# Expert tiles of a decoder layer: the first matrix copied to a fixed buffer and loaded as the stationary operand

## The chip, the cores and the metric

One core of a Trainium2 chip runs the whole kernel. The metric is the time of one execution on the device in microseconds (us). The engines are named PE (TensorE, matmuls), PEld (TensorE's loads of the stationary operand, which overlap its matmuls), DVE (VectorE), ACT (ScalarE), POOL (GpSimd) and SP (SyncE). A trailing q, as in DVEq or PEldq, is the instruction stream of an engine: register operations, waits and loads of registers, which are not counted as busy.

## The reference

A decoder layer on 128 sequences of 64 tokens, 128 features, all in float32: self attention and cross attention (16 heads each), then a layer of eight experts with capacity routing. Only the experts are touched here. With xt the 8192 tokens:

```python
xt = layernorm(x).reshape(T, D)                 # T = 8192, D = 128
probs = softmax(xt @ Wg)                        # 8 experts
...                                             # tok2exp: one expert a token, its top 1024 first
weights = take_along_axis(probs, tok2exp[:, None], axis=1)[:, 0]
for e in range(8):
    gate = where(tok2exp == e, weights, 0.0)
    h = gelu(xt @ W1[e]) @ W2[e]                # W1[e] is 128x256, W2[e] is 256x128
    out = out + gate[:, None] * h
```

The result is x + out.

## The kernel before, in words

Three blocks of code run one after the other: self attention, cross attention, and `routing_and_experts`. The third first finds each token's expert and its place in a list sorted by expert (until about 837 us of the profile), then GpSimd scatters the 64 tiles of rows to `sorted_rows` in DRAM by 64 indirect DMAs (L1121), and then the tile stage runs over NT = 71 tiles of 128 sorted rows. Each tile belongs to one expert. Which one is known only at run time: `m.tile_weights` holds, for each tile, the offset of its expert's matrix, and it has to be loaded into a register of the engine that uses it (`value_load`).

Each engine has its own program for the tile stage, with the order of its work written out by hand as a software pipeline, and semaphores in between:

- SyncE loads tile n's rows into `row`, a ring of 12 (L1106), as soon as the scatter that last used this place has landed.
- VectorE makes `xn` = (row - mean) * rstd (L1333); five iterations later `orow` = y * weight + row (L1340); and three iterations later it copies the turned h from PSUM to `ht` (L1346).
- TensorE turns `xn` (L1166, a transpose), computes h = x W1 with the turned x stationary and W1 moving, 256 columns (L1177), turns the activated h in two halves (L1183), and computes y = h W2 in two accumulated halves (L1171). In iteration n these belong to the tiles n, n-1, n-2 and n-4. At the end of the iteration it loads tile n's register (L1186).
- ScalarE copies the turned x from PSUM to `xt` (L1206) and applies the gelu to h of the tile before, 128x256 from PSUM to `hs` (L1211).
- GpSimd scatters `orow` to the output by an indirect DMA, one a tile (L1126).

A float32 matmul appears in the profile as two MATMUL instructions, and each has a LDWEIGHTS.

```python
            for n in range(NT):
                c = n % RING
                pool.wait_ge(o_ready, n + 1)
                nc.gpsimd.indirect_dma_start(out, ...)
```

The buffers `xn`, `xt`, `hs`, `ht` and all PSUM banks of the stage are double. `wait(eng, sem, value)` is `wait_ge` where the value is above zero. Below, every function that the diff touches.

Of the kernel before, what the change touches and what calls it, by code (L numbers as in the profile page):

```python
# [10 lines left out]
ACT = mybir.ActivationFunctionType  # L11
AX = mybir.AxisListType

P = 128
# [11 lines left out]
E, FF = 8, 256  # L26
TILES = B * T // P
CAP = B * T // E
NT = TILES + E - 1
# [13 lines left out]
def known(v):  # L43

    return isinstance(v, int)


def wait(eng, sem, value):

    if not known(value) or value > 0:  # L50
        eng.wait_ge(sem, value)
# [953 lines left out]
def routing_and_experts(nc, a, m, out):  # L1005


    with ExitStack() as stack:
        s = Memory(nc)
# [6 lines left out]
            s.sem(n) for n in ("probs_done", "thr_done", "rows_done", "slots_done", "scattered"))  # L1016
        tiles_done = s.sem("tiles_done")
        w_loaded, xn_ready, xt_ready, xt_copied = (s.sem("e_" + n) for n in ("w_loaded", "xn_ready", "xt_ready", "xt_copied"))
        h_ready, gelu_ready, turned, ht_copied = (s.sem("e_" + n) for n in ("h_ready", "gelu_ready", "turned", "ht_copied"))
        y_ready, o_ready = s.sem("e_y_ready"), s.sem("e_o_ready")  # L1020
        row_loaded = [s.sem(f"row_loaded{i}") for i in range(RING)]
        out_scattered = [s.sem(f"out_scattered{i}") for i in range(RING)]
        banks = [s.ps(f"bank{i}", [P, 512]) for i in range(8)]
# [1 line left out]
        ps_n = banks[1]  # L1025
        ps_w, ps_s = (banks[i][:, :].rearrange("p (e t) -> p e t", e=E) for i in (2, 3))
        px = [banks[i][:, 0:P] for i in (0, 1)]
        ph = [banks[i][:, 0:FF] for i in (2, 3)]
        pg = [banks[i][:, 0:2 * P].rearrange("p (f n) -> p f n", f=2) for i in (4, 5)]
        py = [banks[i][:, 0:D] for i in (6, 7)]  # L1030
        w1 = s.sb("w1", [P, E, FF])
        w2 = s.sb("w2", [P, E, 2, D])
        row = s.sb("row", [P, RING, ROW])
        xn = s.sb("e_xn", [P, 2, D])
        xt = s.sb("e_xt", [P, 2, P])
        hs = s.sb("hs", [P, 2, FF])
        ht = s.sb("ht", [P, 2, 2, P])
        orow = s.sb("orow", [P, RING, D])
        lg = m.lg
# [91 lines left out]
        @block.tensor  # L1131
        def _(pe):
            pe.wait_ge(tables, 16 * 4)

            def count(i):
                pe.wait_ge(counts_ready, i + 1)
                pe.wait_ge(third_counted, i + 1)
                nc.tensor.matmul(ps_c[:, 0, 0:3], sameh[:, :], cntx[:, 0:3], start=True, stop=False)  # L1138
                nc.tensor.matmul(ps_c[:, 0, 2:3], sameh[:, :], cntx[:, 3:4], start=False, stop=True).then_inc(counted, 1)
            for i in range(ROUNDS):  # L1140
                count(i)

            pe.wait_ge(thr_done, 1)
            nc.tensor.transpose(ps_n[:, 0:P], thr_rows[:, :], m.ident[:, :]).then_inc(thr_back, 1)
            pe.wait_ge(counts_ready, ROUNDS + 1)
            nc.tensor.matmul(ps_c[:, 0, 0:E], m.ones[:, :], cnt[:, :], start=True, stop=True).then_inc(counted, 1)

            pe.wait_ge(counts_ready, ROUNDS + 2)
            rows = tierow[:, :, :].rearrange("p e h -> p (e h)")
            nc.tensor.matmul(ps_c[:, 0, :], m.beforeb[:, :], rows, start=True, stop=True)  # L1150
            nc.tensor.matmul(ps_c[:, 1, :], m.onesb[:, :], rows, start=True, stop=True).then_inc(counted, 1)

            pe.wait_ge(hot_ready, 1)
            nc.tensor.matmul(ps_w[:, :, :], m.beforeb[:, :], hotb[:, :, :], start=True, stop=True).then_inc(counted_hot, 1)
            nc.tensor.matmul(ps_s[:, :, :], m.onesb[:, :], hotb[:, :, :], start=True, stop=True).then_inc(counted_hot, 1)

            pe.wait_ge(w_loaded, 32)
            pe.wait_ge(tiles_done, 1)
            weights = {}
            w1_flat = w1[:, :, :].rearrange("p e n -> p (e n)")  # L1160
            w2_flat = w2[:, :, :, :].rearrange("p e f n -> p (e f n)")

            for n in range(NT + 4):
                if n < NT:
                    pe.wait_ge(xn_ready, n + 1)
                    nc.tensor.transpose(px[n % 2], xn[:, n % 2, :], m.ident[:, :]).then_inc(xt_ready, 1)  # L1166
                i = n - 4
                if i >= 0:
                    pe.wait_ge(ht_copied, i + 1)
                    for f in range(2):  # L1170
                        last = nc.tensor.matmul(py[i % 2], ht[:, i % 2, f, :],  # L1171
                                                w2_flat[:, D * f:][:, bass.ds(weights[i], D)], start=(f == 0), stop=(f == 1))
                    last.then_inc(y_ready, 1)
                i = n - 1
                if 0 <= i < NT:
                    pe.wait_ge(xt_copied, i + 1)
                    nc.tensor.matmul(ph[i % 2], xt[:, i % 2, :], w1_flat[:, bass.ds(weights[i], FF)],  # L1177
                                     start=True, stop=True).then_inc(h_ready, 1)
                i = n - 2
                if 0 <= i < NT:  # L1180
                    pe.wait_ge(gelu_ready, i + 1)
                    for f in range(2):
                        last = nc.tensor.transpose(pg[i % 2][:, f, :], hs[:, i % 2, P * f:P * f + P], m.ident[:, :])  # L1183
                    last.then_inc(turned, 1)
                if n < NT:
                    weights[n] = pe.value_load(m.tile_weights[0:1, n:n + 1], min_val=0, max_val=(E - 1) * FF)  # L1186

        @block.scalar
        def _(act):
            act.wait_ge(shifted_logits, 1)  # L1190
            nc.scalar.activation(lg[:, :, :], lg[:, :, :], ACT.Exp).then_inc(exp_ready, 1)

            for i in range(ROUNDS):
                act.wait_ge(third_found, i + 1)
                if i:
                    act.wait_ge(third_counted, i)
                with nc.allow_low_precision(reason=EXACT):
                    nc.scalar.activation(hita[:, :], hitp[:, :], ACT.Copy, accum_out=cntx[:, 3:4]).then_inc(third_counted, 1)

            act.wait_ge(third_counted, ROUNDS)  # L1200
            nc.scalar.activation(hita[:, 0:1], hitp[:, 0:1], ACT.Gelu)
            for n in range(NT + 1):
                if n < NT:
                    act.wait_ge(xt_ready, n + 1)
                    wait(act, h_ready, n - 1)
                    nc.scalar.activation(xt[:, n % 2, :], px[n % 2], ACT.Copy).then_inc(xt_copied, 1)  # L1206
                i = n - 1
                if i >= 0:
                    act.wait_ge(h_ready, i + 1)
                    wait(act, turned, i - 1)  # L1210
                    nc.scalar.activation(hs[:, i % 2, :], ph[i % 2], ACT.Gelu).then_inc(gelu_ready, 1)  # L1211

        @block.vector
        def _(dve):
            done = [0]

            def then(ins):

                done[0] += 1
                ins.then_inc(step, 1)  # L1220
                dve.wait_ge(step, done[0])
# [102 lines left out]
                                         ends[:, :].unsqueeze(1).broadcast_to([P, NT, E]), ALU.is_ge))  # L1324
            then(nc.vector.tensor_reduce(tile_e[:, :], past[:, :, :], AX.X, ALU.add))
            nc.vector.tensor_scalar(m.tile_weights[:, :], tile_e[:, :], float(E - 1), float(FF), ALU.min, ALU.mult).then_inc(tiles_done, 1)

            for n in range(NT + 5):
                if n < NT:
                    c = n % RING  # L1330
                    dve.wait_ge(row_loaded[c], 16 * (n // RING + 1))
                    wait(dve, xt_ready, n - 1)
                    nc.vector.tensor_scalar(xn[:, n % 2, :], row[:, c, 0:D], row[:, c, MEAN:MEAN + 1], row[:, c, RSTD:RSTD + 1],  # L1333
                                            ALU.subtract, ALU.mult).then_inc(xn_ready, 1)
                i = n - 5
                if i >= 0:
                    at = i % RING
                    dve.wait_ge(y_ready, i + 1)
                    wait(dve, out_scattered[at], 16 * (i // RING))
                    nc.vector.scalar_tensor_tensor(out=orow[:, at, :], in0=py[i % 2], scalar=row[:, at, WEIGHT:WEIGHT + 1],  # L1340
                                                   in1=row[:, at, 0:D], op0=ALU.mult, op1=ALU.add).then_inc(o_ready, 1)
                i = n - 3
                if 0 <= i < NT:
                    dve.wait_ge(turned, i + 1)
                    wait(dve, y_ready, i - 1)
                    nc.vector.tensor_copy(ht[:, i % 2, :, :], pg[i % 2]).then_inc(ht_copied, 1)  # L1346


def decoder_layer(nc, a, out):
    m = Memory(nc)  # L1350
    sorted_rows = nc.dram_tensor("sorted_rows", (NT * P, ROW), F32, kind="Internal").ap()
    with m.ctx:
# [40 lines left out]
        attention(nc, a, m, True)  # L1393
        att.close()
        routing_and_experts(nc, a, m, out)
        m.ctx = keep

# [55 lines left out]
```

## Time and profile before

| | |
|---|---|
| median of the three timed executions | 1029.75 us (1028.71 to 1030.11) |
| the profiled execution's own time | 1030.21 us |
| its span, first to last instruction | 1028.4 us |
| mean granted TensorE clock over the span | 0.886 |
| busy over the span: PE, DVE, ACT, POOL | 77%, 69%, 46%, 41% |
| tile stage, 919 us to the end: PE, DVE, ACT, POOL busy | 90.4, 68.2, 43.8, 70.0 us |

The busy shares are means over stages that have different limits; what a change in the tile stage is worth has to be read from that stage. Times in timelines are microseconds from the start of the span. A busy PE is not PE at its peak, since matmuls overlap.

### The profile page before, as it was taken

What the parts mean: (1) busy time and instruction counts of PE and PEld (TensorE: products, weight loads), DVE (VectorE), ACT (ScalarE), POOL (GpSimd) and SP (SyncE); (2) the same over time, 40 slices, a digit from 0 to 9 for tenths busy, and PEclk for the clock granted to TensorE, in tenths of its full rate; (3) what the DMA queues carried; (4) which work ended last, traced back from release to release, by engine and by line L of the source; (5) the groups of instructions that cost most, each with busy time, mean ns of one, the idle gap of its engine ahead of it and who ended that gap; (6) DMA issues with size and microseconds to landing.
All of it is one profiled execution on the core that took longest, in us unless ns stands there. A gap on an engine that the chain in (4) does not pass through costs nothing. (4 is left out here: it accounts for less than half of the span.)

```text
span 1028.4 us, 20846 instructions
## 1 busy us (share of the span) xinstructions
PE 790.5 (77%) x6660; PEld 595.7 (58%) x6692; DVE 706.6 (69%) x1596; ACT 469.7 (46%) x896; POOL 420.9 (41%) x660
## 2 busy tenths in 40 slices
PE   4999999999999767999999999999510000019994
PEld 2677667666767545777777777777410000009884
DVE  4788788888878555788888888877358850007773
ACT  3655565556555324665666666675211100004441
POOL 5321231122120255555555444532212137756775
PEclk9999999999999968999999999999755555559997
DMA  4800000000000364000001000000020001123331
GB/s 133 199 22 11 10 10 20 10 10 20 1 1 1 62 95 80 22 12 22 21 20 41 20 20 20 10 1 2 1 98 0 0 21 53 53 68 86 103 101 41
DMA packets 49575, 39.17 MB, mean 38 GB/s; under 512 B 7779, under 2 KB 42981, under 8 KB 49265
## 3 DMA queue, kind: packets, MB, share of 16 engines
q1 hardware_dynamic: 44912, 29.83, 12.1%
q0 software_dynamic: 4320, 8.53, 2.5%
q8 instruction: 29, 0.48, 0.2%
q10 hardware_dynamic: 288, 0.13, 0.1%
q14 instruction: 26, 0.20, 0.1%
HBM read 20.69 MB, written 13.78 MB: 34 GB/s over the span
## 5 line engine op out<-in xcount | busy, mean ns | idle before, releaser
L899 DVE TENSOR_REDUCE self_mx<-self_sc 128x16 f32<-128x1024 f32 x64 | 78.4, 1225 | 31.6 <-PE self_sc L497 31.1
L373 POOL TENSOR_SCALAR kx<-self_kt,gmask,bkg 128x512 f32<-128x512 f32 x32 | 24.4, 772 | 173.6 <-ACT self_kt L742 173.6
L1166 PE MATMUL bank<-consts,e_xn 128*128 128x128 f32 x71 | 20.7, 292 | 93.9 <-DVE e_xn L1333 93.9
L790 ACT ACTIVATE cross_pts<-cross_pt 128x512 f32<-128x512 f32 x128 | 69.1, 590 | 48.8 <-PE cross_pt L512 48.7
L790 ACT ACTIVATE self_pts<-self_pt 128x512 f32<-128x512 f32 x128 | 69.0, 591 | 42.7 <-PE self_pt L512 42.3
L1333 DVE TENSOR_SCALAR e_xn<-row 128x128 f32<-128x128 f32 x71 | 26.0, 367 | 87.3 <-DMA row<-sorted_rows 86.7
L899 DVE TENSOR_REDUCE cross_mx<-cross_sc 128x16 f32<-128x1024 f32 x64 | 78.4, 1225 | 9.6 <-PE cross_sc L497 5.5
L1126 POOL DMA_INDIRECT out_dram<-orow,row x71 | 70.0, 986 | 32.2 <-DVE orow L1340 17.9
L906 DVE TENSOR_TENSOR self_sh<-self_sc,self_mx 128x1024 f32<-128x1024 f32 x64 | 78.4, 1225 | 6.9
L906 DVE TENSOR_TENSOR cross_sh<-cross_sc,cross_mx 128x1024 f32<-128x1024 f32 x64 | 78.2, 1223 | 4.7
L1121 POOL DMA_INDIRECT sorted_rows<-rows,slots x64 | 62.0, 969 | 47.4 <-DVE slots L1320 28.2
L1206 ACT ACTIVATE e_xt<-bank 128x128 f32<-128x128 f32 x71 | 19.7, 278 | 114.9 <-PE bank L1166 114.9
L512 PE MATMUL cross_pt<-consts,cross_sh 128*128 128x128 f32 x512 | 68.0, 276 | 4.5 <-DVE cross_c L927 3.1
L512 PEld LDWEIGHTS cross_pt<-consts,cross_sh 128*128 128x128 f32 x512 | 57.9, 142 | 22.6 <-issue 22.2
L547 PE MATMUL cross_pv<-cross_pts,vb 128*36 128x128 f32 x1024 | 69.0, 277 | 0.0
L547 PE MATMUL self_pv<-self_pts,vb 128*36 128x128 f32 x1024 | 68.5, 276 | 0.1
L512 PE MATMUL self_pt<-consts,self_sh 128*128 128x128 f32 x512 | 67.1, 274 | 1.8 <-DVE ctx L927 1.4
L512 PEld LDWEIGHTS self_pt<-consts,self_sh 128*128 128x128 f32 x512 | 57.4, 140 | 16.8 <-issue 16.7
L497 PE MATMUL cross_sc<-kx,qx 64*128 64x256 f32 x512 | 66.6, 380 | 0.0
L497 PE MATMUL self_sc<-kx,qx 64*128 64x256 f32 x512 | 66.6, 380 | 0.0
L1166 PEld LDWEIGHTS bank<-consts,e_xn 128*128 128x128 f32 x71 | 10.2, 144 | 96.7 <-issue 92.9
L727 ACT ACTIVATE qx<-cross_job,bqs 32x512 f32<-32x512 f32 x62 | 42.2, 681 | 52.2 <-PE cross_job L572 51.0
(232 smaller groups left out, 1959.5 us busy)
## 6 DMA issues: line engine op xcount, KB each, us to landing
sorted_rows<-pad SPq DMA_DIRECT2D x1, 4686.0 KB, 23.0
row<-sorted_rows SPq DMA_DIRECT2D x71, 66.0 KB, 1.9
self_xin<-x_tiles_dram SPq DMA_DIRECT2D x16, 256.0 KB, 2.8
cross_xin<-x_rows_dram SPq DMA_DIRECT2D x16, 256.0 KB, 2.8
ctxt<-ctx SPq DMA_DIRECT2D x62, 64.0 KB, 2.4
cross_ct<-ctx_turned_dram SPq DMA_DIRECT2D x11, 256.0 KB, 2.5
w<-w_dram SPq DMA_DIRECT2D x2, 1024.0 KB, 6.2
early<-ctx_turned_dram SPq DMA_DIRECT2D x5, 256.0 KB, 7.2
```

The source lines that it names most:

```text
L373: nc.gpsimd.tensor_scalar(m.kx[:, fu, :, g, :], keys_of(f).rearrange("p (b k) -> p b k", b=UB), m.gmask[:, g:g + 1], m.bkg[:, n_att, g:g + ...
L497: last = nc.tensor.matmul(sc[c % 2][:, jj, :, b, :], m.qx[r, u, 2 * c + b, :, :], m.kx[r, u, 2 * c + b, :, :], start=False, stop=(b == 1))
L512: last = nc.tensor.transpose(pt[:, jj, g, :], sh[:, c % 2, G * jj + g, :], m.ident[:, :])
L547: last = nc.tensor.matmul(pv[64 * jj:64 * jj + 4 * OW, g, :], m.vb[:, u, c, 2 * g + jj, :, :, :].rearrange("p b c w -> p (b c w)"), pts[:, ...
L727: nc.scalar.activation(m.qx[r, fu, :, c % 2, :], job[r, :].rearrange("p (b q) -> p b q", b=UB), ACT.Identity, bias=m.bqs[r, n_att:n_att + ...
L790: nc.scalar.activation(pts[:, c % 2, jj, :, :], pt[:, jj, :, :], ACT.Exp).then_inc(exp_ready, 1)
L899: nc.vector.tensor_reduce(mx[:, c % 2, :], scores_of(c), AX.X, ALU.max).then_inc(max_ready, 1)
L906: nc.vector.tensor_tensor(sh[:, c % 2, :, :].rearrange("p h (b k) -> p (h b) k", b=2), scores_of(c), mx[:, c % 2, :].unsqueeze(2).broadcas ...
L1121: nc.gpsimd.indirect_dma_start(m.sorted, bass.IndirectOffsetOnAxis(ap=slots[:, t:t + 1], axis=0), m.rows[:, t // UT, t % UT, :], None).the ...
L1126: nc.gpsimd.indirect_dma_start(out, bass.IndirectOffsetOnAxis(ap=row[:, c, INDEX:ROW].bitcast(I32), axis=0), orow[:, c, :], None, bounds_c ...
L1166: nc.tensor.transpose(px[n % 2], xn[:, n % 2, :], m.ident[:, :]).then_inc(xt_ready, 1)
L1333: nc.vector.tensor_scalar(xn[:, n % 2, :], row[:, c, 0:D], row[:, c, MEAN:MEAN + 1], row[:, c, RSTD:RSTD + 1], ALU.subtract, ALU.mult).the ...
```

## The change

The first matrix of the tile's expert is copied by VectorE from `w1` to a small double buffer `w1t` at a fixed address, for which VectorE loads the tile's register itself. TensorE then takes `w1t` as the stationary operand, in two halves of 128 columns, and the turned x as the moving one. h comes out turned, 128 hidden features by 128 tokens for each half. The gelu writes it directly to `ht`, and the two transposes, the PSUM banks `pg`, the buffer `hs` and the copy of L1346 are gone. On TensorE, the second product moves from tile n-4 to tile n-2 and behind the first product, with a wait for `o_ready` added. On VectorE, `orow` moves from tile n-5 to n-3. The copy of tile n waits until the first product of tile n-2 is done.

```diff
-        pg = [banks[i][:, 0:2 * P].rearrange("p (f n) -> p f n", f=2) for i in (4, 5)]
+        ph = [banks[i][:, 0:2 * P].rearrange("p (f n) -> p f n", f=2) for i in (2, 3)]
-        hs = s.sb("hs", [P, 2, FF])
+        w1t = s.sb("w1t", [P, 2, FF])
 TensorE
-            for n in range(NT + 4):
+            for n in range(NT + 2):
                 if n < NT:
                     pe.wait_ge(xn_ready, n + 1)
                     nc.tensor.transpose(px[n % 2], xn[:, n % 2, :], m.ident[:, :]).then_inc(xt_ready, 1)
-                i = n - 4
+                i = n - 1
+                if 0 <= i < NT:
+                    pe.wait_ge(w1_copied, i + 1)
+                    pe.wait_ge(xt_copied, i + 1)
+                    for f in range(2):
+                        last = nc.tensor.matmul(ph[i % 2][:, f, :], w1t[:, i % 2, P * f:P * f + P], xt[:, i % 2, :],
+                                                start=True, stop=True)
+                    last.then_inc(h_ready, 1)
+                i = n - 2
                 if i >= 0:
-                    pe.wait_ge(ht_copied, i + 1)
+                    pe.wait_ge(gelu_ready, i + 1)
+                    wait(pe, o_ready, i - 1)
                     for f in range(2):
                         last = nc.tensor.matmul(py[i % 2], ht[:, i % 2, f, :],
                                                 w2_flat[:, D * f:][:, bass.ds(weights[i], D)], start=(f == 0), stop=(f == 1))
                     last.then_inc(y_ready, 1)
-                i = n - 1
-                if 0 <= i < NT:
-                    pe.wait_ge(xt_copied, i + 1)
-                    nc.tensor.matmul(ph[i % 2], xt[:, i % 2, :], w1_flat[:, bass.ds(weights[i], FF)],
-                                     start=True, stop=True).then_inc(h_ready, 1)
-                i = n - 2
-                if 0 <= i < NT:
-                    pe.wait_ge(gelu_ready, i + 1)
-                    for f in range(2):
-                        last = nc.tensor.transpose(pg[i % 2][:, f, :], hs[:, i % 2, P * f:P * f + P], m.ident[:, :])
-                    last.then_inc(turned, 1)
                 if n < NT:
                     weights[n] = pe.value_load(m.tile_weights[0:1, n:n + 1], min_val=0, max_val=(E - 1) * FF)
 ScalarE
                     act.wait_ge(h_ready, i + 1)
-                    wait(act, turned, i - 1)
-                    nc.scalar.activation(hs[:, i % 2, :], ph[i % 2], ACT.Gelu).then_inc(gelu_ready, 1)
+                    wait(act, y_ready, i - 1)
+                    nc.scalar.activation(ht[:, i % 2, :, :], ph[i % 2], ACT.Gelu).then_inc(gelu_ready, 1)
 VectorE
-            for n in range(NT + 5):
+            for n in range(NT + 3):
                 if n < NT:
+                    weight = dve.value_load(m.tile_weights[0:1, n:n + 1], min_val=0, max_val=(E - 1) * FF)
+                    wait(dve, h_ready, n - 1)
+                    nc.vector.tensor_copy(w1t[:, n % 2, :], w1_flat[:, bass.ds(weight, FF)]).then_inc(w1_copied, 1)
                     c = n % RING
                     dve.wait_ge(row_loaded[c], 16 * (n // RING + 1))
                     wait(dve, xt_ready, n - 1)
                     nc.vector.tensor_scalar(xn[:, n % 2, :], ...).then_inc(xn_ready, 1)
-                i = n - 5
+                i = n - 3
                 if i >= 0:
                     at = i % RING
                     dve.wait_ge(y_ready, i + 1)
                     wait(dve, out_scattered[at], 16 * (i // RING))
                     nc.vector.scalar_tensor_tensor(out=orow[:, at, :], ...).then_inc(o_ready, 1)
-                i = n - 3
-                if 0 <= i < NT:
-                    dve.wait_ge(turned, i + 1)
-                    wait(dve, y_ready, i - 1)
-                    nc.vector.tensor_copy(ht[:, i % 2, :, :], pg[i % 2]).then_inc(ht_copied, 1)
```

Ahead of VectorE's loop there are now waits for the loaded matrices and for its own `tiles_done`.

## Rows read from the trace of the kernel before

**Rows 1.** Groups of instructions, 919 to 1029 us; count, busy us, mean ns, idle before.
```profile
L1126 POOL DMA_INDIRECT out_dram<-orow,row x71 | 70.0, 986 | 32.2 <-DVE orow L1340 17.9 <-issue 14.3
...
L1211 ACT ACTIVATE hs<-bank 128x256 f32<-128x256 f32 x71 | 27.3, 385 | 43.1 <-PE bank L1177 43.1
L1333 DVE TENSOR_SCALAR e_xn<-row 128x128 f32<-128x128 f32 x71 | 26.0, 367 | 87.3 <-DMA row<-sorted_rows 86.7 <-PE bank L1166 0.5
```
**Rows 2.** Timeline of POOL, first and last output scatter: start us, us.
```profile
929.43 0.99 POOL L1126 DMA_INDIRECT out_dram<-orow,row  x1 [10.88 <-DVE orow L1340]
...
1019.78 0.98 POOL L1126 DMA_INDIRECT out_dram<-orow,row  x1 [0.30 <-issue]
```
**Rows 3.** Timeline of DVE and PE, one tile of the steady stretch.
```profile
961.58 0.61 PE L1171 MATMUL bank<-w,ht 128*128 x4
961.67 0.42 DVE L1346 COPY ht<-bank 128x256 f32<-128x256 f32 x1 [0.30 <-PE bank L1183]
...
962.02 0.34 DVE L1333 TENSOR_SCALAR e_xn<-row 128x128 f32<-128x128 f32 x1
962.03 0.60 PE L1177 MATMUL bank<-w,e_xt 128*128 x2
...
962.27 0.35 DVE L1340 SCALAR_TENSOR_TENSOR orow<-bank,row 128x128 f32<-128x128 f32 x1
962.47 0.38 PE L1183 MATMUL bank<-consts,hs 128*128 128x128 f32 x2
...
962.68 0.27 PE L1166 MATMUL bank<-consts,e_xn 128*128 128x128 f32 x1
...
962.88 0.43 DVE L1346 COPY ht<-bank 128x256 f32<-128x256 f32 x1 [0.27 <-PE bank L1183]
```
**Rows 4.** Timeline where the ring ran out of rows and PE idled.
```profile
970.15 0.35 DVE L1333 TENSOR_SCALAR e_xn<-row 128x128 f32<-128x128 f32 x1 [0.77 <-DMA row<-sorted_rows]
...
970.56 0.33 PE L1166 MATMUL bank<-consts,e_xn 128*128 128x128 f32 x1 [0.42 <-DVE e_xn L1333]
...
970.72 0.61 PE L1171 MATMUL bank<-w,ht 128*128 x4
```
**Rows 5.** Timeline, start and end of the tile stage.
```profile
921.72 0.35 DVE L1333 TENSOR_SCALAR e_xn<-row 128x128 f32<-128x128 f32 x1 [82.91 <-DMA row<-sorted_rows]
...
925.92 1.06 PE L1177 MATMUL bank<-w,e_xt 128*128 x2
...
928.22 0.35 DVE L1340 SCALAR_TENSOR_TENSOR orow<-bank,row 128x128 f32<-128x128 f32 x1
...
1014.80 0.35 DVE L1340 SCALAR_TENSOR_TENSOR orow<-bank,row 128x128 f32<-128x128 f32 x1 [0.36 <-PE bank L1171]
```
**Rows 6.** Groups by shape, VectorE, whole span: conversions within SBUF.
```profile
L1302 DVE CAST hotb<-hot 128x512 bf16<-128x512 f32 x1 | 0.4, 428 | 0.0
...
L173 DVE CAST beforeb<-consts 128x128 bf16<-128x128 f32 x1 | 0.2, 163 | 0.0
```
**Rows 7.** Lines L1186 and L1171, 960.5 to 961.7: ns min/median/max, start.
```profile
L1186 PEldq TENSOR_LOAD <-tile_weights x1: 301/301/301, 960.6 to 960.6; - x1
...
L1171 PEldq ALU_OP  x1: 32/32/32, 961.3 to 961.3; - x1
```
**Rows 8.** Line L51 over the whole span, VectorE's stream.
```profile
L51 DVEq ALU_OP  x204: 40/40/50, 61.4 to 672.9; - x102
```
**Rows 9.** Timeline, a scatter and a long `xn`.
```profile
979.75 0.98 POOL L1126 DMA_INDIRECT out_dram<-orow,row  x1 [0.30 <-DVE orow L1340]
...
980.17 0.61 DVE L1333 TENSOR_SCALAR e_xn<-row 128x128 f32<-128x128 f32 x1
```
**Rows 10.** Windows: length, busy PE, PEld, DVE, ACT, POOL, granted clock, DMA.
```profile
925.00:928.00 3.00, 3.00 (x14) 2.50 (x13) 1.23 (x4) 1.34 (x5) 0.00 (x0) 0.54 0.34 85
928.00:935.00 7.00, 7.00 (x54) 6.40 (x53) 5.26 (x18) 3.36 (x11) 4.35 (x5) 1.00 0.18 56
...
712.70:716.10 3.40, 2.29 (x26) 1.91 (x27) 2.69 (x3) 1.68 (x3) 3.10 (x8) 1.00 0.00 0
```

More of the change, by code:

```diff
@@ L1018, in routing_and_experts @@
         w_loaded, xn_ready, xt_ready, xt_copied = (s.sem("e_" + n) for n in ("w_loaded", "xn_ready", "xt_ready", "xt_copied"))
-        h_ready, gelu_ready, turned, ht_copied = (s.sem("e_" + n) for n in ("h_ready", "gelu_ready", "turned", "ht_copied"))
+        h_ready, gelu_ready, w1_copied = (s.sem("e_" + n) for n in ("h_ready", "gelu_ready", "w1_copied"))
         y_ready, o_ready = s.sem("e_y_ready"), s.sem("e_o_ready")
@@ L1027, in routing_and_experts @@
         px = [banks[i][:, 0:P] for i in (0, 1)]
-        ph = [banks[i][:, 0:FF] for i in (2, 3)]
-        pg = [banks[i][:, 0:2 * P].rearrange("p (f n) -> p f n", f=2) for i in (4, 5)]
+        ph = [banks[i][:, 0:2 * P].rearrange("p (f n) -> p f n", f=2) for i in (2, 3)]
         py = [banks[i][:, 0:D] for i in (6, 7)]
@@ L1159, in _ @@
             weights = {}
-            w1_flat = w1[:, :, :].rearrange("p e n -> p (e n)")
             w2_flat = w2[:, :, :, :].rearrange("p e f n -> p (e f n)")
-            for n in range(NT + 4):
+            for n in range(NT + 2):
                 if n < NT:
@@ L1326, in _ @@
             nc.vector.tensor_scalar(m.tile_weights[:, :], tile_e[:, :], float(E - 1), float(FF), ALU.min, ALU.mult).then_inc(tiles_done, 1)
-            for n in range(NT + 5):
+            dve.wait_ge(w_loaded, 32)
+            dve.wait_ge(tiles_done, 1)
+            w1_flat = w1[:, :, :].rearrange("p e n -> p (e n)")
+            for n in range(NT + 3):
                 if n < NT:
+                    weight = dve.value_load(m.tile_weights[0:1, n:n + 1], min_val=0, max_val=(E - 1) * FF)
+                    wait(dve, h_ready, n - 1)
+                    nc.vector.tensor_copy(w1t[:, n % 2, :], w1_flat[:, bass.ds(weight, FF)]).then_inc(w1_copied, 1)
                     c = n % RING
```

## The prediction

> **What bounds the kernel now.** The page comes first: in its 40 slices the last four are the tile stage, after 83 us in which VectorE had nothing to do. The diff touches only that stage, 919 us to the end, so everything before it is taken as it is. The groups of that stage come next [rows 1]. GpSimd's output scatter (L1126) has the telling idle column: 32.2 us, of which 10.88 stand before the first one [rows 2]. What is left is 21.3 us over 70 scatters, 0.30 us each, the gap that the last one has too, with work waiting. The first and the last of the 71 show the same from the other side [rows 2]: 929.43 to 1019.78 is 90.35 us for 70 steps, 1.291 us a tile, without one hole. GpSimd sets the end.
>
> The other engines run a little faster than that. One tile of the steady stretch [rows 3]: the copy to `ht` starts at 961.67 and again at 962.88, 1.21 us a tile. TensorE does that with no gap; its shares start to start are 0.45 (L1171), 0.44 (L1177), 0.21 (L1183) and the 0.11 left for the transpose of L1166. What they gain on GpSimd is stored in the ring of 12: the last `orow` is made at 1014.80, its scatter starts at 1019.78, 4.98 us later, against 1.21 us for the first tile (928.22 to 929.43) [rows 2, 5]. So 3.77 us of slack, and 0.08 us a tile, is all that VectorE and TensorE may lose before the end moves.
>
> **What the change removes.** TensorE's two transposes (L1183): 0.21 us a tile, to 1.00. VectorE's copy of 0.42 us from PSUM (L1346) [rows 3]. The pipeline is two steps shorter. The activation keeps its 256 columns and its 0.385 us [rows 1]. The first matrix product stays at four passes of 128 columns where it was two of 256, about 0.45 us. None of this is on GpSimd, so by itself it brings only an earlier first scatter.
>
> **What it adds.** Per tile on VectorE a register load and a copy of 128x256 from SBUF to SBUF; on TensorE a wait for that copy and for `o_ready`; and an order. VectorE works strictly in order: load register, copy(n), `xn`(n), `orow`(n-3). Copy(n) waits until product n-2 has read its half of `w1t`. TensorE's order is transpose(n), product(n-1), second product(n-2), and transpose(n) waits for `xn`(n). Put together, copy(n) → `xn`(n) → transpose(n) → product(n-1) → copy(n+1): a ring that must be walked once per tile, with nothing in parallel. In the kernel before, `xn`(n) needed only transpose(n-2), and nothing ahead of it waited for a product. Behind the waiting copy stand `xn`(n) and `orow`(n-3), so TensorE and GpSimd wait for it too. The other new waits ask for things done about a tile earlier (`w1_copied`, `o_ready` on TensorE, `y_ready` on ScalarE) and are costed at nothing; if one were late, it would add its lateness to the same ring. I cost the new ring.
>
> 1. Copy start to `xn` start. The `ht` copy of 0.42 us lets the next start after 0.34 (961.67 to 962.02) [rows 3], its duration less 0.08. The new copy is not in the trace. Nearest rows, both SBUF to SBUF, from fp32: 128 columns 0.163, 512 columns 0.428 [rows 6]; on the line between them 256 columns take 0.25. Above it is bounded by the PSUM copy's 0.42, below by 0.163. I take 0.25, so 0.17 for this step (0.08 to 0.34).
> 2. `xn` start to transpose start: 970.15 to 970.56, where TensorE stood idle for it [rows 4]; 0.40 for an `xn` of the usual 0.34.
> 3. Transpose start to the first matmul behind it from rest: 970.56 to 970.72, 0.16 [rows 4].
> 4. Four passes from first start to last end: 0.61 [rows 4], and 0.03 from the last end to VectorE's next start (962.47+0.38 to 962.88) [rows 3].
>
> Sum 0.17 + 0.40 + 0.16 + 0.61 + 0.03 = 1.37 us a tile, above GpSimd's 1.29.
>
> The register load gives a second ring on VectorE's instruction stream. TensorE has the same load before: it begins at 960.6 and the next instruction at 961.3, 0.67 us, plus about 0.1 for the address [rows 7]. VectorE's stream is slower at such things, 40 ns [rows 8] where TensorE's takes 32 [rows 7] for one register operation, a factor 1.25; so 0.79 (unscaled) to 0.98 (scaled, with the dispatch). It can only start once `orow`(n-3) has been dispatched, 0.25 after `xn` (962.02 to 962.27) [rows 3]. Ring: 0.25 + 0.98 + 0.17 = 1.40 (low end 1.21). A third runs over two tiles: `xn` → transpose → product → second product → `orow` two tiles on → register load → copy → `xn`: 0.40 + 0.16 + 0.45 + 0.61 + 0.03 + 0.98 + 0.17 = 2.80, again 1.40. If the address arithmetic of the copy comes behind its wait for the product, the first ring gains 0.15 and is 1.52. Three loops at 1.37 to 1.40, and a chance of 1.52: I take 1.42 us a tile.
>
> **VectorE's copy and GpSimd's descriptors.** `xn`, SBUF to SBUF, takes 0.61 instead of 0.34 when it starts about 0.42 us into a scatter, and ends just after it (980.17, scatter at 979.75) [rows 9]; its mean is 367 ns for that reason [rows 1]. The scatters keep their 1.291 us through all of it. So GpSimd holds VectorE up, not the other way. In the new loop GpSimd would follow `orow` by 1.21 us, which puts its sensitive stretch where VectorE loads the register; no cost is charged, 0.27 us a tile at most if the phases fall badly. The Trainium skill (SBUF — State Buffer, "SBUF: two separate sides") says the opposite as well: a two-port VectorE operation, such as an fp32 copy within SBUF, shuts GpSimd out while it writes descriptors. By that rule GpSimd could slow, which is rival C; the trace shows only the half in which VectorE waits. The same skill (VectorE: DVE Perf Modes, "The TRN2 errata") has (58 + columns/2)/0.96 for such a copy, 0.19 us as an estimate where I use 0.25; with it the sum below would be some 4 us lower.
>
> **The clock.** It rises from 1.2 to 2.4 GHz between the windows of 925 to 928 and 928 to 935, TensorE being busy throughout the first [rows 10]. At half clock the ring is 0.17 + 0.45 + 0.21 + 1.06 + 0.04 = 1.93 us (1.06 is L1177's group at 925.92 [rows 5]; the small ones are the steps above, stretched), and TensorE's own work 2.0, so it is as busy as before and should warm as before. Later it is at 1.00 of 1.42 us. [...]
>
> **The sum.** `xn`(0) stays at 921.72 [rows 5]: register load and first copy fall into the wait for the row. The second costs a register load (about 1.1), the next three the half-clock ring or part of it: `xn`(4) at 928.4. 66 tiles × 1.42 = 93.7, `xn`(70) at 1022.1. Drain: 0.40 to the transpose, 0.16 + 0.45 + 0.45 for it and the two products ahead, 0.61 + 0.03 for product 70, 0.39 + 0.05 for the activation, 0.61 + 0.03 for the last: 3.2, `orow`(70) at 1025.3. Its scatter 1.21 later, at 1026.5, for there is no backlog; then as before 8.6 us to the end (1019.78 to 1028.4). Span 1035.1, 6.7 us longer. The profiled execution took 1030.21, 0.46 above the median of the three timed ones, 1029.75; so 1036.9 in a profile and 1036.5 as a median. Each 0.01 us a tile is 0.66 us.
>
> **Rivals.**
> A, the other side: GpSimd stays the bound. It decides at 1.29 us a tile. Then only the fill counts: at half clock the first `orow` would be some 0.85 us earlier (927.4 against 928.22), giving 1028.9. For it: VectorE's busy time falls, TensorE's too, and the rings exceed 1.29 by 0.08 to 0.13 only. Against: all three rings must be over-costed, and the first is almost wholly made of rows. To gain 2 us the fill would have to more than double its gain.
> B: the register load on VectorE also waits for the engine to be empty. Then it starts 0.35 later, 0.60 after `xn`: 0.60 + 1.00 + 0.17 = 1.77, 1059.6. TensorE's load does not do that: at 960.6 its matmuls go on [rows 3, 7]. The Trainium skill's `tensor_load` floor of about 600 ns (DMA: Bandwidth & Descriptors, "Latency and other measured facts") would put 0.3 on mine, 1.70 and 1055; the load measured here took 0.3 in the stage before.
> C: the copy shuts GpSimd out for its length: 1.29 + 0.25 = 1.54 a scatter, 1028.9 + 70 × 0.25 = 1046.4. Against it: `xn` never did that.
> D: the gaps let the clock fall to 1.2 GHz: 1.97 a tile, about 1073.
>
> **How the numbers follow.** The loop between 1.33 and 1.60 us, 1030.6 to 1048.4: 0.66, with 1036.5 in it. A 0.15, B 0.10, C 0.06, D 0.03. The range leaves out D, most of B and the faster edge of A: 1029 to 1050; the likeliest case's own is 1030.6 to 1045 (1.33 to 1.55). A measurement of this kernel tells 0.2% (2.06 us) from no change: under 1027.7 is faster, up to 1031.8 (a loop under 1.35) the same. Faster 0.05, same 0.17 (0.12 of A, 0.05 of the loop's low end), slower 0.78.
>
> **What would show it.** Profile after: scatters 1.42 us apart, each released by `orow`, idle gaps above 0.30; `xn` no longer waiting for rows of the ring (no stall like that of 970); TensorE idle some 0.4 us a tile ahead of L1166, released by `xn`; VectorE idle ahead of the copy, released by the product or by its own stream; the copy 0.25 us; clock 1.00 from 928. Wrong would be a scatter step of 1.291 (A), a register load of well over 0.4 us or one that starts only at `orow`'s end (B), scatters longer than 0.99 us (C).

## The result, and the profile after

The changed kernel takes 1047.08 us (median of 4 runs, 1045.79 to 1047.68), the kernel before 1029.3 us in the same comparison: a ratio of 1.0166, 95% interval 1.0153 to 1.0179. The change makes it 1.7% slower, 17.8 us. The forecast was 1036.5 us, 6.75 us above the median it started from; the direction held, the size was well under half of what came.

The profiled execution took 1045.79 us with a span of 1044.0 us. First the groups of instructions of the tile stage, as in [rows 1]: count, busy us, mean ns, idle time before.

```profile
L1125 POOL DMA_INDIRECT out_dram<-orow,row x71 | 74.7, 1052 | 43.6 <-issue 29.7 <-DVE orow L1342 13.8
...
L1335 DVE TENSOR_SCALAR e_xn<-row 128x128 f32<-128x128 f32 x71 | 24.4, 344 | 81.5 <-DMA row<-sorted_rows 81.3 <-issue 0.2
L1164 PE MATMUL bank<-consts,e_xn 128*128 128x128 f32 x71 | 24.0, 338 | 112.8 <-DVE e_xn L1335 112.8
L1331 DVE COPY w1t<-w 128x256 f32 x70 | 20.8, 296 | 51.6 <-PE bank L1170 51.2 <-issue 0.4
```

Two new idle columns stand out. VectorE waits 51 us ahead of its copy for the first product (L1170), and TensorE now waits ahead of the transpose (L1164) for `xn`: 113 us, of which some 92 lie before its first transpose in both kernels. That leaves 21 us in the stage, where the kernel before had 2 (its column has 93.9 us). GpSimd is idle 43.6 us instead of 32.2. Its first and last scatters, against [rows 2]:

```profile
928.20 0.99 POOL L1125 DMA_INDIRECT out_dram<-orow,row  x1 [10.15 <-DVE orow L1342]
...
1035.36 0.98 POOL L1125 DMA_INDIRECT out_dram<-orow,row  x1 [0.30 <-issue]
```

107.16 us for 70 steps, 1.531 us a tile, where it was 1.291. The first came 1.2 us earlier, the last 15.6 us later. One tile of the steady stretch, against [rows 3] (timeline of VectorE, TensorE and GpSimd, start and length in us):

```profile
985.33 0.30 DVE L1331 COPY w1t<-w 128x256 f32 x1 [0.71 <-PE bank L1170]
985.41 1.07 POOL L1125 DMA_INDIRECT out_dram<-orow,row  x1 [0.46 <-issue]
985.54 0.34 DVE L1335 TENSOR_SCALAR e_xn<-row 128x128 f32<-128x128 f32 x1
985.80 0.34 DVE L1342 SCALAR_TENSOR_TENSOR orow<-bank,row 128x128 f32<-128x128 f32 x1
...
985.94 0.33 PE L1164 MATMUL bank<-consts,e_xn 128*128 128x128 f32 x1 [0.29 <-DVE e_xn L1335]
...
986.10 0.62 PE L1170 MATMUL bank<-e_xt,w1t 128*128 128x128 f32 x4
...
986.56 0.61 PE L1178 MATMUL bank<-w,ht 128*128 x4
...
986.85 0.29 DVE L1331 COPY w1t<-w 128x256 f32 x1 [0.71 <-PE bank L1170]
```

From one copy to the next it is 1.52 us: 0.21 to `xn`, 0.40 to the transpose, 0.16 to the product, 0.62 for it, and 0.13 to the next copy. The chain of waits (what released each instruction, followed back) names the same ring, and in it the piece between product and copy that the forecast left out (here one turn of it):

```profile
985.54 0.35 DVE e_xn L1335
985.89 0.04 issue
985.94 0.33 PE bank L1164
986.26 0.47 PE bank L1170 x4
986.73 0.03 issue
986.76 0.05 DVEq L1331
986.81 0.05 issue
986.85 0.06 DVE w1t L1331
```

`DVEq L1331` is VectorE's stream forming the address of the copy. It comes after the product, not during it. The load of the register lies elsewhere (VectorE's stream, ns and start):

```profile
L1329 DVEq TENSOR_LOAD <-tile_weights x1: 301/301/301, 985.7 to 985.7; - x1
L1329 DVEq FUSED_REGOPS  x1: 190/190/190, 986.0 to 986.0; - x1
L1329 DVEq SEQ_ASSERT  x1: 23/23/23, 986.3 to 986.3; - x1
```

It is over at 986.3, some 0.4 us before the product is. The clock, against [rows 10]: 0.50 from 925 to 929.7 and 1.00 from 929.8, so it rose about 2 us later than in the kernel before. The columns are the length of the stretch, busy us of PE, PEld, DVE, ACT and POOL, the clock, the DMA share and GB/s.

```profile
925.00:929.70 4.70, 4.70 (x22) 4.34 (x22) 1.80 (x6) 1.61 (x5) 0.99 (x1) 0.50 0.19 40
929.80:935.00 5.20, 4.28 (x34) 3.65 (x32) 2.65 (x10) 2.26 (x7) 3.23 (x4) 1.00 0.23 62
...
1020.00:1030.00 10.00, 8.24 (x63) 6.99 (x61) 5.11 (x20) 4.58 (x14) 6.81 (x8) 1.00 0.17 51
```

### The profile page after: what moved, and what is told of

It reads as the page before. It is cut to its first block and busy times, and to the rows that moved or that the text cites. A ratio compares the mean times of both kernels' runs of the same rounds, so it can differ in the third digit from the quotient of the medians.

```text
span 1044.0 us, 21163 instructions
## 1 busy us (share of the span) xinstructions
PE 790.7 (76%) x6692; PEld 590.5 (57%) x6692; DVE 697.0 (67%) x1596; ACT 472.1 (45%) x896; POOL 424.2 (41%) x660
## 5 line engine op out<-in xcount | busy, mean ns | idle before, releaser
L1164 PE MATMUL bank<-consts,e_xn 128*128 128x128 f32 x71 | 24.0, 338 | 112.8 <-DVE e_xn L1335 112.8
L1125 POOL DMA_INDIRECT out_dram<-orow,row x71 | 74.7, 1052 | 43.6 <-issue 29.7
L1164 PEld LDWEIGHTS bank<-consts,e_xn 128*128 128x128 f32 x71 | 10.0, 141 | 127.2 <-issue 92.6
```

Of the source, the lines that this page charges most:

```text
L1125: nc.gpsimd.indirect_dma_start(out, bass.IndirectOffsetOnAxis(ap=row[:, c, INDEX:ROW].bitcast(I32), axis=0), orow[:, c, :], None, bounds_c ...
```

## The experiments

All but one, the last, start from the changed kernel. Where a run leaves part of the work out, its expectation says which. Each time stands beside the kernel before on the same chip (its medians were 1030.68 us beside three places, `xn` ahead of the copy, one load and the removal alone; 1029.77 beside both edits together, half of the copy, the product first and the idle copy; 1029.4 beside the fixed address and the copy on ScalarE). The theory under test is the ring; its rivals are the register load, VectorE's work as such, and scatters stretched by the copies.

**Three places for the copied matrix.**

```diff
-        w1t = s.sb("w1t", [P, 2, FF])
+        w1t = s.sb("w1t", [P, 3, FF])
-                    wait(dve, h_ready, n - 1)
+                    wait(dve, h_ready, n - 2)
```
(and n % 3, i % 3 for its places)

> w1t has three places instead of two, so the copy of tile n waits for the first product of tile n-3, which is done a whole tile earlier. Nothing else is changed. If the one-tile ring copy, xn, transpose, product, copy sets the 1.52 us a tile, it is opened: the copy starts as soon as VectorE's stream has loaded the register and formed the address. The next loop then decides, the two-tile one over the second product and orow, about 1.33 us by the rows of the changed kernel, or GpSimd with scatters of 1.07 + 0.30 = 1.37 us: 1035 to 1038 us. If the register load on VectorE's stream sets the pace, 1.52 us stays and the time is that of the changed kernel, 1047 us. If GpSimd's scatters, slowed by the copies, set it, 1047 us as well.

Measured: 1032.4 us, ratio 1.0022 (1.0012 to 1.0033). It is 1.7 us above the kernel before on its chip, so one more buffer gives back 16 of the 17.8 us, more than the 1035 to 1038 us expected. The register load was still done 71 times, so it did not set the 1.52 us. The timeline of VectorE shows the loop that is next:

```profile
984.88 0.34 DVE L1335 TENSOR_SCALAR e_xn<-row 128x128 f32<-128x128 f32 x1
985.18 0.35 DVE L1342 SCALAR_TENSOR_TENSOR orow<-bank,row 128x128 f32<-128x128 f32 x1
985.99 0.29 DVE L1331 COPY w1t<-w 128x256 f32 x1 [0.46 <-issue]
986.20 0.34 DVE L1335 TENSOR_SCALAR e_xn<-row 128x128 f32<-128x128 f32 x1
986.55 0.35 DVE L1342 SCALAR_TENSOR_TENSOR orow<-bank,row 128x128 f32<-128x128 f32 x1
987.31 0.29 DVE L1331 COPY w1t<-w 128x256 f32 x1 [0.41 <-issue]
```

1.32 us in the tile shown: 0.21 from the copy to `xn`, 0.35 to `orow`, 0.76 to the next copy, which now waits for nothing but its own stream ("issue"). This is the loop over the register load that the forecast had put at 1.40 us; the chain of waits here runs through `xn`, `orow`, the load (L1329) and the address (L1331), tile after tile, and not through the two-tile loop that the expectation named.

**`xn` ahead of the copy.**

```diff
                 if n < NT:
-                    weight = dve.value_load(...)
-                    wait(dve, h_ready, n - 1)
-                    nc.vector.tensor_copy(w1t[:, n % 2, :], ...)
                     ...
                     nc.vector.tensor_scalar(xn[:, n % 2, :], ...)
+                    weight = dve.value_load(...)
+                    wait(dve, h_ready, n - 1)
+                    nc.vector.tensor_copy(w1t[:, n % 2, :], ...)
                 i = n - 3
```

> Only VectorE's order changes: xn of tile n first, then the register load and the copy of tile n, then orow of tile n-3. The transpose of tile n no longer stands behind a copy that waits for a product. By the ring theory the loop of one tile is gone, VectorE and TensorE fall under 1.29 us a tile, and GpSimd's scatters set the pace again: 1027 to 1029 us if a scatter still takes 1.29 us, 1033 to 1035 us if the copies stretch it to 1.37 us. If the register load and the copy cost by their length on VectorE, the order does not matter and 1047 us stays.

Measured: 1029.31 us, ratio 0.999 (0.998 to 0.9999), 0.3 us above the range expected, on a chip where the kernel before took 1030.68. The instructions, the waits and the two places are the same; only the order on one engine differs. All of the loss is gone. GpSimd is the bound again, scatter behind scatter with 0.30 us between:

```profile
928.18 1.00 POOL L1125 DMA_INDIRECT out_dram<-orow,row  x1 [9.43 <-DVE orow L1342]
...
1018.85 0.98 POOL L1125 DMA_INDIRECT out_dram<-orow,row  x1 [0.31 <-issue]
```

From the first scatter to the last that is 1.295 us a tile. Of the kernels that leave nothing out this is the fastest, but by 0.1% only, about what this measurement can tell.

**One register load.**

```diff
+            weight = dve.value_load(m.tile_weights[0:1, 0:1], ...)
             for n in range(NT + 3):
                 if n < NT:
-                    weight = dve.value_load(m.tile_weights[0:1, n:n + 1], ...)
```

> VectorE loads the register once, for tile 0, and every tile copies the matrix of that expert: the 70 other register loads are left out, the address arithmetic, the copy and all waits stay. By the ring theory the loads are hidden behind the wait for the product (the last operation of the load ends some 0.48 us before the address is formed): 1.52 us a tile and 1046 to 1048 us. If the load is what sets the pace, up to 0.58 us a tile goes, down to GpSimd's 1.29 or 1.37 us: 1029 to 1036 us.

Measured: 1039.37 us, ratio 1.0083 (1.0065 to 1.0101). This is neither of the two results expected: 1.43 us a tile, 0.10 less than the 1.52 of the changed kernel. The expectation said that the address arithmetic stays; it does not. With one register for all tiles the address is formed once, and no register operation of the copy's line is left in the loop. So this run took two things away at once, and the next one separates them.

**A fixed source address, with all register loads.**

```diff
-                    nc.vector.tensor_copy(w1t[:, n % 2, :], w1_flat[:, bass.ds(weight, FF)])
+                    nc.vector.tensor_copy(w1t[:, n % 2, :], w1_flat[:, 0:FF])
```

> VectorE still loads the register for every tile, but the copy takes its source from a fixed address, so the register operation that forms the address is left out, and with it the right expert's matrix. All waits and the copy stay. If the address arithmetic behind the wait for the product is the 0.10 us by which the ring was longer than reckoned, and the load is hidden, the result is that of one load: 1.43 us a tile, 1039 to 1040 us. If the 0.10 us came from the load, 1.52 us and 1046 to 1048 us.

Measured: 1039.76 us, ratio 1.009 (1.0066 to 1.0113). The loads are back and cost nothing; the address alone is worth what both were worth together. Its timeline, VectorE:

```profile
984.90 0.29 DVE L1331 COPY w1t<-w 128x256 f32<-128x256 f32 x1 [0.62 <-PE bank L1170]
...
986.32 0.29 DVE L1331 COPY w1t<-w 128x256 f32<-128x256 f32 x1 [0.61 <-PE bank L1170]
```

The step is 1.42 to 1.43 us, 0.10 less than 1.52, and 0.10 is what the chain above has for the address: 0.05 of register operation and 0.05 of issue behind it.

**Half of the copy.**

```diff
-                    nc.vector.tensor_copy(w1t[:, n % 2, :], w1_flat[:, bass.ds(weight, FF)])
+                    cols = FF if n < 2 else P
+                    nc.vector.tensor_copy(w1t[:, n % 2, 0:cols], w1_flat[:, bass.ds(weight, cols)])
```

> From tile 2 on VectorE copies 128 of the 256 columns of the first matrix; the other half of the matrix is left out. All waits, the register load and the address arithmetic stay. By the ring theory the copy's length counts once per tile: it goes from 0.29 us to about 0.23, so 1.45 to 1.47 us a tile and 1042 to 1043 us, 3.5 to 5 us under the changed kernel. If the copy were hidden, or if only the order and waits counted and not its length, 1047 us.

Measured: 1042.18 us, ratio 1.0113 (1.0098 to 1.0128), as expected. The copy takes 0.229 us on average instead of 0.296, and the step of the loop is 1.455 us instead of 1.52: 0.067 us less copy, some 0.065 us less step. VectorE is idle 0.7 us a tile, and yet its copy counts in full.

**First product ahead of the transpose.**

```diff
             for n in range(NT + 2):
-                if n < NT:            # transpose(n)
                 i = n - 1             # first product
+                if n < NT:            # transpose(n)
                 i = n - 2             # second product
```

> The changed kernel with one change on TensorE: the first product of tile n-1 is issued ahead of the transpose of tile n. VectorE's order and the two places stay. By the ring theory the product no longer stands behind the xn of the next tile, the ring is cut at another place, and GpSimd sets the pace: 1.29 to 1.37 us a tile, 1028 to 1034 us. If what costs is VectorE's own sequence of load, address, copy, xn and orow, or the wait for the product as such, the time stays at 1045 to 1048 us.

Measured: 1032.42 us, ratio 1.0021 (1.0012 to 1.0031), in the range expected for a ring cut open. The ring can be cut on TensorE's side as well. VectorE's program is that of the changed kernel, line for line, so neither its load, its copy nor its wait for the product is by itself what costs.

**The removal alone.**

```diff
+                    if n < 2:
                         weight = dve.value_load(...)
-                    wait(dve, h_ready, n - 1)
                         nc.vector.tensor_copy(w1t[:, n % 2, :], ...)
```
(and TensorE waits for these two copies only)

> VectorE copies the first matrix for tiles 0 and 1 only; the other 69 register loads and copies on VectorE are left out, and so are their waits, and later tiles use what lies in w1t. What the change removes (two transposes, the copy from PSUM, two pipeline steps) is left alone. The theory says that this part is worth almost nothing, since GpSimd's scatters at 1.29 us a tile set the end: only the first scatter comes up to 2.5 us earlier, 1026.5 to 1029 us. If the removal were worth its 0.21 us a tile on TensorE, the time would be about 1014 us. Scatters of 0.985 us instead of 1.07 would show that the copies stretch them.

Measured: 1028.19 us, ratio 0.9978 (0.9967 to 0.9989), scatters 1.293 us apart. Taking the two transposes and the PSUM copy away is worth 2.5 us here (1.1 to 3.4 by the interval) and nothing per tile. In the profile the first scatter comes at 927.54 instead of 929.43, with the first `xn` at the same time (921.67 and 921.72). This is what the change would bring if the copy were free.

**Three places and `xn` first.** Both edits above together.

> Three places for w1t and xn ahead of the copy, both together. By the ring theory GpSimd's 1.29 us a scatter is the only bound left and the fill is the shortest: with three places alone the first scatter started at 926.4 us, so the last should start near 1017 us: 1026.5 to 1028.5 us, 0.2% to 0.4% faster than before. If overlaps of the copy with a scatter's start stretch the scatters to 1.32 us, as with three places alone, 1029 to 1030 us.

Measured: 1029.38 us, ratio 0.9993 (0.9984 to 1.0002). The time misses the first range, and it lies in the second without the 1.32 us a scatter that went with it: the rate is 1.295 us, but the first scatter came at 929.26, not 926.4. The expectation had taken that 926.4 for an effect of the buffer. It was luck: the first `xn` started at 920.53 in that execution and at 923.12 in this one, and the last scatter ahead of the tile stage, in code that no edit touches, at 916.38 and 918.88. From the first `xn` to the first scatter it is 5.9 us with three places, 6.1 us with `xn` first and 6.1 us with both. The two edits together are not better than the order alone.

**The copy on ScalarE.**

```diff
 ScalarE, behind its copy of xt
+                    weight = act.value_load(m.tile_weights[0:1, n:n + 1], ...)
+                    nc.scalar.activation(w1t[:, n % 2, :], w1_flat[:, bass.ds(weight, FF)], ACT.Copy)
```
(VectorE's load, wait and copy are gone)

> ScalarE loads the register and copies the matrix, behind its copy of xt and ahead of the gelu; VectorE does xn and orow alone. The wait for the product of two tiles before is the one that ScalarE has already. The transpose no longer stands behind the matrix's copy. By the ring theory the rate is set by GpSimd at 1.29 us a tile if ScalarE (0.28 + about 0.4 + 0.385 us of work and the load's 0.6 us of its stream) keeps under it: 1028 to 1031 us. If ScalarE's own chain (transpose, xt, load, copy, gelu) becomes the longest, up to 1.5 us a tile and 1045 us.

Measured: 1031.68 us, ratio 1.0019 (1.0008 to 1.003), just above the range expected for GpSimd's pace. The copy takes 0.416 us there. With the work off VectorE's path to the transpose the ring of 1.52 us is gone: the scatters of the steady stretch are 1.32 us apart, 1.340 on average with one long gap (below). What keeps them 0.03 us above GpSimd's 1.29 was not settled.

**The kernel before with an idle copy.**

```diff
                     nc.vector.tensor_scalar(xn[:, n % 2, :], ...)
+                    nc.vector.tensor_copy(spare[:, n % 8, :], w1_rows[:, 0:FF])
```

> The kernel before, with one more copy of 128x256 within SBUF per tile on VectorE, behind xn, from a fixed address to places that nobody reads, with no wait. VectorE has room for it (about 1.05 of 1.21 us a tile), and the copies drift through all phases of the scatters, which run with no gap. If a copy can hold GpSimd up, scatters longer than 0.985 us appear in some phases: at most 1.07 us in all of them would be 6 us in 71 tiles, 1031 to 1036 us. If VectorE only waits for GpSimd, scatters stay at 0.985 us and the time within 0.1% of before.

Measured: 1031.73 us, ratio 1.0014 (1.0005 to 1.0023). The time lies in the range expected for stretched scatters, but not for that reason: 69 of 71 scatters keep 0.98 to 0.99 us (the other two took 1.23 and 1.13), and it is mostly VectorE's copy that is stretched, from 0.29 to 0.44 us on average:

```profile
L1338 DVE COPY spare<-w 128x256 f32<-128x256 f32 x71 | 31.0, 437 | 0.0
```

The scatters take 1.6 us longer from the first to the last than in the kernel before. Of this 1.2 us are a single gap in GpSimd's work (below), for which too little finished work was waiting, and 0.4 us are the two long scatters.

## Why the prediction was right or wrong, point by point

- **What bounds the kernel before**: right, GpSimd's scatters at 1.291 us. The removal alone and `xn` ahead of the copy both run at 1.29 again. The slack was read too high: 0.08 us a tile holds for a tile without a wait for rows, while 3.77 us over 70 tiles is 0.05.
- **What the removal is worth**: right, nothing per tile. In all it is 2.5 us, where rival A had an earlier first `orow` of 0.85 us.
- **The mechanism**: right. The ring copy, `xn`, transpose, product, copy is the chain of waits after, and it goes away when it is cut at any of three places: another buffer, VectorE's order, TensorE's order. The other new waits cost nothing, as charged: ahead of the second product (L1178) TensorE is idle 0.1 us in the whole stage.
- **The failed step is the size of that ring**, the choice of 1.42 us a tile with the address arithmetic left out of it; it measured 1.52. Term by term, forecast and measured: copy to `xn` 0.17 and 0.21, since the copy takes 0.296 us, not the 0.25 on the line between two conversions to bf16 [rows 6], nor the 0.19 of the prediction's other estimate; `xn` to transpose 0.40 and 0.40; transpose to product 0.16 and 0.16; product 0.61 and 0.62; product to copy 0.03 and 0.13. The last one is the address arithmetic. The text had it as a case, "if the address arithmetic of the copy comes behind its wait", 0.15 us and a ring of 1.52, and then chose between the cases instead of settling which holds. It holds: the register operation of L1331 runs at 986.76, behind the product's end at 986.73, and without it the step is 1.42 to 1.43. The steady step is 1.52 us: 1.37 + 0.10 from the address + 0.04 from the copy + 0.01 from the product. That the prediction's case has the same 1.52 is luck in part, as it had 0.15 for the address and nothing for the longer copy.
- **The sum**: the span came out 8.9 us longer than forecast. `xn`(4) was due at 928.4 and came at 928.51, which is luck too: the fill took 0.5 us longer than forecast, and the first `xn` came 0.4 us earlier (921.34). From there to `xn`(70) 101.5 us passed instead of 93.7: about 6.8 us for the 0.10 us in some 65 tiles, 0.4 since the clock rose during the tile after and not before it, 0.5 in two tiles of 1.77 and 1.81 us, in at least one of which (1008.37) `xn` was stretched by a scatter. The drain took 3.6 us, not 3.2, and left a backlog of 0.6 us at GpSimd, since the last three `orow` come faster than it scatters.
- **Second and third loop (the register load)**: the second was put at 1.40 us and found at 1.32 with three places. From `orow` to the copy it was 0.76 to 0.81 us where the prediction had 0.98. The third was not seen by itself. In the changed kernel the load is hidden: with a fixed address all 71 loads are free. Rival B is out; the load starts before `orow` does (985.7 against 985.80). The Trainium skill (DMA: Bandwidth & Descriptors, "Latency and other measured facts") states a floor of about 600 ns for a `tensor_load`. The load instruction took 0.30 us here, and 0.58 us with the two operations behind it, so the 0.3 us that rival B would have put on by that floor did not come.
- **Copy and scatter (rival C)**: out as a bound, but the forecast's "GpSimd holds VectorE up, not the other way" was wrong, and its sign for C came: 58 of the 71 scatters last 1.07 us instead of 0.985. It cost nothing here. GpSimd is idle 0.46 us a tile, of which 0.30 stand between its scatters in any case, so it had 0.16 us to spare. The prediction said of C that "`xn` never did that"; the kernel before has one scatter, of tile 48, in which it did (the first two lines below: 1.03 us). How long the scatter becomes follows from where the operation ends. The next two lines are from half of the copy, the last from the fixed address, whose copy stands above at 984.90:

```profile
991.19 0.34 DVE L1333 TENSOR_SCALAR e_xn<-row 128x128 f32<-128x128 f32 x1
991.35 1.03 POOL L1126 DMA_INDIRECT out_dram<-orow,row  x1 [0.30 <-issue]
...
985.82 0.23 DVE L1332 COPY w1t<-w 128x128 f32 x1 [0.71 <-PE bank L1170]
985.89 1.00 POOL L1125 DMA_INDIRECT out_dram<-orow,row  x1 [0.45 <-issue]
...
985.07 0.98 POOL L1125 DMA_INDIRECT out_dram<-orow,row  x1 [0.44 <-issue]
```

In the changed kernel the copy ends 0.21 us into the scatter, the `xn` of the kernel before 0.18, half of the copy 0.15 and the copy with the fixed address 0.12. The scatters are 0.085, 0.05, 0.018 and 0.00 us longer than 0.984: each time about what the operation runs beyond 0.13 us into the scatter, an estimate from these four. Where a copy began 0.03 us ahead of a scatter or less, it was mostly the copy that got longer (0.36 us, second copy of the fixed-address kernel). The direction agrees with the Trainium skill (SBUF — State Buffer, "SBUF: two separate sides"), by which the one that starts first keeps the shared ports for its whole instruction.

- **The clock (rival D)**: right that it does not fall: between 1020 and 1030 us TensorE was busy 8.24 of 10 us, and the granted clock was 1.00 (2.4 GHz). It rose at 929.8 us, though, and not at 928.
- **Rival A** was to decide at 1.29 us a tile. The kernels with the ring cut confirm that point; the changed kernel's 1.52 is far above it.

## What to carry to other kernels

On an engine that works in order, an instruction that waits for a late product delays everything behind it. Look for the ring that leads from what is behind it back to that product, and add up the ring. Include the address arithmetic, which here started only when the wait was over: 0.10 us a tile. A busy share of 51%, as VectorE had between 1020 and 1030 us, says nothing about such a ring; a third buffer or the order of two instructions opened it here. And work taken from an engine that is not the bound, two transposes and a copy in this case, brings only what the start of the bound gains.

## What the runs showed of the hardware that was not expected

GpSimd has one gap at tile 49 that has nothing to do with data. In the changed kernel, timeline of GpSimd:

```profile
1002.16 1.07 POOL L1125 DMA_INDIRECT out_dram<-orow,row  x1 [0.46 <-issue]
...
1005.29 0.99 POOL L1125 DMA_INDIRECT out_dram<-orow,row  x1 [2.06 <-DVE orow L1342]
```

The `orow` that it is put down to was started at 1002.54, and the scatter came 2.75 us later, against 1.14 us in the tiles around. The step before the scatter of tile 49 is 3.13 us here, 2.92 with three places, 2.82 with the product first, 3.04 with one load and with the fixed address, 3.06 with half of the copy, 2.89 with the copy on ScalarE and 2.47 with the idle copy. The kernel before, `xn` ahead of the copy (with two or three places) and the removal alone have no such step. But their GpSimd stream has the same gap. It executes one MOVE for each scatter, 0.03 to 0.04 us after its `orow` has ended, but for tile 50 and in some kernels 51. The two for tiles 49 and 50, in the changed kernel and in the kernel before:

```profile
L1125 POOLq MOVE  x2: 29/29/29, 1002.9 to 1005.1; - x2
...
L1126 POOLq MOVE  x2: 29/29/29, 989.4 to 991.6; - x2
```

They stand 2.16 us apart in all twelve kernels, whatever the step of the loop is. Where GpSimd has a backlog its stream is several us ahead of the scatters (989.4 against the scatter at 992.69 in the kernel before, tile 49), and the gap disappears behind work that is under way; where it has none, the scatter of tile 49 waits for it. The changed kernel catches up within six tiles, at 1.29 us each. The product first does not get back the 1.5 us, which is the larger part of the 2.65 us by which it stays above the kernel before; three places, 1.7 us above it, lost 1.6 us in the gap and got back 0.6 at most in the 21 tiles behind it. What GpSimd's stream does in the 2.16 us no row shows.
